# Projection dealt in four slots a tile and one slot behind each exchange, lifts one slot into the gap, and 1024 padding rows in the gathered table

## What was changed

A tile has four slots in place of five. Behind each exchange one slot is dealt, where it was one and two in turn. ScalarE lifts the keys behind one slot of the gap in place of two. The statistics of a tile are taken 27 slots ahead in place of 31. The padding entries point to 1024 rows of zeros in place of one, spread by lane and column; the rows are written by one DMA early in the first stage, and the edge loads now also wait for a GpSimd iota that fills the padding columns.

```diff
-DUMMY = NT * P
+DUMMY, ZROWS = NT * P, 1024
...
-        table_d = dram("table", [DUMMY + 1, TW], F32)
+        table_d = dram("table", [DUMMY + ZROWS, TW], F32)
...
-        PIECES, BATCH = 5, 5
+        PIECES, BATCH = 4, 5
         SLOTS = PIECES * NT + 7
-        LANE, GAP, EARLY, BUCKETS = 18, 3, 2, 16
-
-        def dealt(step):
-
-            return 1 + step % 2
-
-        def phase_slots(steps):
-            return GAP + sum(dealt(e) for e in range(steps))
+        LANE, GAP, EARLY, BUCKETS = 18, 3, 1, 16
...
         def first_sync(sp):
             sp.wait_ge(S("edges_cleared"), 1)
+            sp.wait_ge(S("pad_cols_set"), 1)
...
-            sp.dma_start(table_d[DUMMY:DUMMY + 1, :], zeros[0:1, 0:TW]).then_inc(S("cleared"), 16)
+            sp.dma_start(table_d[DUMMY:DUMMY + ZROWS, :].rearrange("(j p) c -> p j c", p=P),
+                         zeros[:, 0:TW].unsqueeze(1).to_broadcast([P, ZROWS // P, TW])).then_inc(S("cleared"), 16)
...
         def first_pool(pool):
+            pool.iota(col_t[:, HEAD // P:SW], pattern=[[1, P]], base=DUMMY, channel_multiplier=7).then_inc(S("pad_cols_set"), 1)
             pool.iota(iota_i[:, :], pattern=[[1, P]], base=0, channel_multiplier=0)
+            pool.iota(pad_col[:, :], pattern=[[1, P]], base=0, channel_multiplier=P)
...
                 turn_all(rows_ps, turn_t[first_turn if k == 8 else 0], "rows_turned")
-                slots(phase_slots(k - 7))
+                slots(GAP + k - 7)
                 pe.wait_ge(S("to_cols"), k - 7)
                 turn_all(cols_ps, turn_r[(k - 8) % 2], "cols_turned")
-                slots(phase_slots(7))
+                slots(GAP + 7)
...
-                i = tile_at(s, -31)
+                i = tile_at(s, -27)
                 if i is not None:
                     stats(i)
...
-            v.memset(col_t[:, HEAD // P:SW], DUMMY).then_inc(S("edges_cleared"), 1)
...
+            o(v.tensor_scalar(pad_col[:, :], pad_col[:, :], ZROWS - 1, None, ALU.bitwise_and))
+            dve.wait_ge(S("v_steps"), o.n)
+            o(v.tensor_scalar(pad_col[:, :], pad_col[:, :], DUMMY, None, ALU.add))
...
-            o(v.tensor_scalar(pad_key[:, :], pad_key[:, :], 13, DUMMY, ALU.logical_shift_left, ALU.bitwise_or))
+            o(v.tensor_scalar(pad_key[:, :], pad_key[:, :], 13, None, ALU.logical_shift_left))
+            dve.wait_ge(S("v_steps"), o.n)
+            o(v.tensor_tensor(pad_key[:, :], pad_key[:, :], pad_col[:, :], ALU.bitwise_or))
...
-                    exchange(turn_t[turn], of, *parts(1 << j), dealt(6 - j))
+                    exchange(turn_t[turn], of, *parts(1 << j), 1)
```

More of the change, by code:

```diff
@@ L61, in build @@
     assert (E + NBK * 127) // P <= USED <= GT <= SW and 0 < REST <= G and ROWS6 < PAD0 and (2 * N + NE * 127) // P <= MT
+    assert P - 1 + 7 * (P - 1) < ZROWS and DUMMY + ZROWS <= 8192
     ctx = ExitStack()
@@ L130, in build @@
         pad_on = take(1, P)
+        pad_col = take(1, P, I32)
         pad_n, pad_count = take(1, 1, I32), take(1, 1)
@@ L686, in first_scalar @@
                 last.then_inc(S("rows_lifted"), 1)
-                slots(phase_slots(k - 7) - EARLY)
+                slots(GAP + k - 7 - EARLY)
                 T = turn_t[0]
@@ L693, in first_scalar @@
                 a(halves(T[:, 512:SW], 64, 1), halves(cols_ps[:, 512:SW], 64, 1), ACT.Copy).then_inc(S("cols_lifted"), 1)
-                slots(phase_slots(7) - EARLY)
+                slots(GAP + 7 - EARLY)
             slots(SLOTS)
@@ L795, in first_vector @@
             slots = Slots(piece)
-            v.memset(row_t[:, HEAD // P:SW], LAST_KEY - 63 * P)
-            v.memset(col_t[:, HEAD // P:SW], DUMMY).then_inc(S("edges_cleared"), 1)
+            v.memset(row_t[:, HEAD // P:SW], LAST_KEY - 63 * P).then_inc(S("edges_cleared"), 1)
             v.memset(ones[:, :], 1.0).then_inc(S("ones_ready"), 1)
@@ L959, in first_vector @@
                     w = SW if D < P else 6 * P
-                    lift(to[:, 0:w], rows_ps[:, 0:w], *parts(D), dealt(0))
+                    lift(to[:, 0:w], rows_ps[:, 0:w], *parts(D), 1)
                 elif D == 2 * P:
                     lift(to, rows_ps, lambda x: x[:, 512:640], lambda x: x[:, 768:896], 0)
-                    lift(to, rows_ps, lambda x: x[:, 0:256], lambda x: x[:, 256:512], dealt(0))
+                    lift(to, rows_ps, lambda x: x[:, 0:256], lambda x: x[:, 256:512], 1)
                 else:
-                    lift(to, rows_ps, lambda x: x[:, 0:384], lambda x: x[:, 512:896], dealt(0))
-                of, turn, step = to, 1, 0
+                    lift(to, rows_ps, lambda x: x[:, 0:384], lambda x: x[:, 512:896], 1)
+                of, turn = to, 1
                 while D > 1:
-                    D, step = D // 2, step + 1
+                    D //= 2
                     to = turn_r[turn]
                     if D < P:
-                        exchange(to, of, *parts(D), dealt(step))
+                        exchange(to, of, *parts(D), 1)
                     elif D == P:
                         o(v.tensor_copy(to[:, 768:896], of[:, 768:896]))
-                        exchange(to[:, 0:768], of[:, 0:768], *parts(D), dealt(step))
+                        exchange(to[:, 0:768], of[:, 0:768], *parts(D), 1)
                     else:
@@ L977, in first_vector @@
                         exchange(to, of, lambda x: x[:, 512:640], lambda x: x[:, 768:896], 0)
-                        exchange(to, of, lambda x: x[:, 0:256], lambda x: x[:, 256:512], dealt(step))
+                        exchange(to, of, lambda x: x[:, 0:256], lambda x: x[:, 256:512], 1)
                     of, turn = to, 1 - turn
@@ L985, in first_vector @@
                 of, turn = turn_t[0], 1
-                lift(of, cols_ps, *parts(64), dealt(0))
+                lift(of, cols_ps, *parts(64), 1)
                 for j in range(5, -1, -1):
```

## What the kernel has to compute

```python
xn = _layernorm(x)
h = xn @ W_layer.T + b_layer                      # projected rows
a1, a2 = (h @ w_a1.T + b_a1)[:, 0], (h @ w_a2.T + b_a2)[:, 0]
v = leaky_relu(a1[row] + a2[col], 0.01)           # row = src, col = dst: 106250 edges
ev = exp(v - segment_max(v, row)[row])
att = ev / segment_sum(ev, row)[row]
gnn = segment_sum(att[:, None] * h[col], row)     # each edge reads row col of h
# mix, on the same xn
q, k, v = split(xn @ W_qkv + b_qkv)               # q and k less their mean
k2, q2 = k * k / sum(k * k), q * q / sum(q * q)   # then l2-normalised over rows, over channels
t2 = q2 @ (k2.T @ v) / sqrt(N)
mix = (v + t2) @ W_out + b_out
x = x + gnn + mix
x = x + ffn(_layernorm(x))                        # top 2 of 8 experts
```

## The kernel as it stood

| | before |
|---|---|
| median of 3 runs | 2767.6 us |
| profiled execution, its own time | 2769.59 us |
| its span | 2767.9 us |
| PE busy | 2252.9 us (81%) |
| DVE busy | 1798.7 us (65%) |
| ACT busy | 1281.9 us (46%) |
| POOL busy | 1132.8 us (41%) |
| mean granted TensorE clock | 0.864 of full speed |

### Its profile

How to read it: one execution, slowest core, us unless ns; L and a number is a source line. 1 busy time by engine, 2 the same in 40 slices (tenths; PEclk the granted TensorE clock), 3 DMA queues, 4 the chain that set the end, 5 groups by cost and what they waited for, 6 DMA issues and landing times.

```text
span 2767.9 us, 47065 instructions
## 1 busy us (share of the span) xinstructions
PE 2252.9 (81%) x12468; PEld 1836.9 (66%) x12485; DVE 1798.7 (65%) x6067; ACT 1281.9 (46%) x3812; POOL 1132.8 (41%) x1159
## 2 busy tenths in 40 slices
PE   3799847888778787877788777542999999999998
PEld 2566636666556666655556555331999999999997
DVE  8677747777777777777777777553555555555553
ACT  7666645555555555555555555441222222222222
POOL 0000046666666666666666663255122222121112
PEclk7999957888888878798888888555999999999999
DMA  2344323344444343443344335564122222222221
GB/s 81 110 119 136 99 78 105 108 111 111 112 111 110 103 111 108 110 111 104 107 112 111 103 100 53 176 196 144 30 35 36 34 35 35 36 36 36 36 36 28
DMA packets 148308, 245.62 MB, mean 89 GB/s; under 512 B 27873, under 2 KB 107618, under 8 KB 147286
## 3 DMA queue, kind: packets, MB, share of 16 engines
q0 software_dynamic: 62352, 142.72, 22.9%
q1 hardware_dynamic: 85702, 99.93, 12.2%
HBM read 182.39 MB, written 60.15 MB: 88 GB/s over the span
## 4 chain that ended last, share of the span: by engine, by line
PE 52%; issue 17%; DVE 14%; another core or an unknown queue 6%; ACT 4%; DVEq 4%; POOL 1%; DMA 1%; SPq 0%; ACTq 0%; POOLq 0%
PE psum L1703 19%; PE psum L1189 10%; PE psum L1736 10%; PE psum L515 3%; DVE arena L1288 3%; PE psum L1180 3%; DVEq L1307 3%; PE psum L1197 2%; PE psum L494 1%; DVE arena L1299 1%; DVE arena L1332 1%; ACT arena L586 1%; DVE arena L1271 1%; DVE arena L1362 1%
## 5 line engine op out<-in xcount | busy, mean ns | idle before, releaser
L1140 POOL DMA_INDIRECT arena<-table,arena x878 | 847.5, 965 | 510.5 <-issue 232.2
L1189 PE MATMUL psum<-arena 128*128 128x257 f32 x1756 | 656.7, 493 | 260.4 <-issue 143.4
L1189 PEld LDWEIGHTS psum<-arena 128*128 128x128 f32 x1756 | 345.0, 230 | 471.3 <-issue 361.7
L1288 DVE SCALAR_TENSOR_TENSOR arena<-arena,psum 128x257 f32 x878 | 420.8, 479 | 214.8 <-remote 108.9
L1703 PE MATMUL psum<-arena 128*128 128x128 f32 x4620 | 552.1, 275 | 0.6 <-ACT arena L1758 0.6
L1703 PEld LDWEIGHTS psum<-arena 128*128 128x128 f32 x4620 | 542.5, 192 | 6.7 <-issue 0.9
L1840 POOL DMA_INDIRECT out<-arena x105 | 163.1, 1554 | 667.0 <-ACT arena L1765 617.1
L1216 ACT ACTIVATE arena<-arena 128x128 f32<-128x128 bf16 x880 | 280.9, 390 | 111.9 <-DVE arena L1302 71.7
L1736 PE MATMUL psum<-arena 128*128 x1260 | 290.5, 379 | 0.8 <-ACT arena L1765 0.8
L1229 ACT ACTIVATE arena<-arena 128x128 f32<-128x128 bf16 x880 | 281.2, 391 | 7.1
L1180 PEld LDWEIGHTS psum<-arena 128*128 128x128 f32 x1760 | 256.2, 217 | 26.8 <-issue 20.7
(11 more groups left out here) (338 smaller groups left out, 2935.7 us busy)
## 6 DMA issues: line engine op xcount, KB each, us to landing
mix_inputs<-arena SPq DMA_DIRECT2D x147, 128.0 KB
arena<-table,arena POOLq DMA_INDIRECT x878
arena<-expert_in SPq DMA_DIRECT2D x105, 129.0 KB
arena<-in_x SPq DMA_DIRECT2D x98, 128.0 KB
arena<-mix_inputs SPq DMA_DIRECT2D x49, 256.0 KB
arena<-in_w SPq DMA_DIRECT2D x6, 1364.0 KB
out<-arena SPq DMA_DIRECT2D x50, 128.0 KB
table<-arena SPq DMA_DIRECT2D x49, 129.0 KB
```

The costliest lines, as they stand in the source:

```text
L1140: pool.indirect_dma_start(rows_in[j][:, q * TW:(q + 1) * TW], None, table_d[:, :], bass.IndirectOffsetOnAxis(ap=col_all[:, t:t + 1], axis=0))\
L1189: mm(psum[4 + q][:, 0:C + 1], weight[b][:, q * P:(q + 1) * P], rows_in[g][:, q * TW:q * TW + C + 1], start=True, stop=True).then_inc(S("pr ...
L1288: v.scalar_tensor_tensor(here, here, alpha[(j - 5) % RING][:, q:q + 1], psum[4 + q][:, 0:C + 1], ALU.mult, ALU.add).then_inc(S("acc_done"), 1)
```

## A guess before measuring

TensorE was taken to set the pace in the sort with projection. Gains of 12 (wait covered), 2 (lifts) and 1 (padding) less 1 (added steps) made 14 us, shaded to 12: 2756 us, range 2741 to 2770.

## Measured

The kernel now needs 0.65% more time.

Over 10 runs each, the changed kernel took 2790.4 us (median; 2785.06 to 2797.56) and the kernel before 2773.95 us (2767.24 to 2777.18). The ratio is 1.0065, with a 95% interval of 1.0053 to 1.0078: the change costs 16.5 us by the medians and 18 us by the ratio. The profiled executions span 2788.9 and 2767.9 us, 21.0 us apart.

A forecast was written before the change was run, and what follows sets the result against it.

The forecast's parts named there:

- The step that failed: Sort with projection: gram matmuls cover TensorE's 24.3 us wait for the lift of the turned tile; about 12 us kept.
- That VectorE would take over: Sort with projection: VectorE's chain of dependent exchanges, nearly as long, takes over, so only about half of 24.3 us is kept.
- The 25 us of TensorE's idle time: Sort with projection: at most TensorE's idle 19 us of 208, scaled to the stage's 270 us, can go.
- Lifts: Sort with projection: lifting a slot earlier may give VectorE 2 us in the gaps.
- Padding: Last gathered tiles: one-row reads are dearer but mostly hidden, 1 us gained; added VectorE steps and iota cost about 1 us.
- The adverse case that the prediction named: Long phases: blocked ScalarE and one slot per exchange starve TensorE, idle up 5% of 270 us, about 2781 us; slower: 0.12.

## Review

### Why the prediction was wrong

The forecast was 2756 us, 12 us less than the 2767.6 us known then, with a range of 2741 to 2770 us; the kernel took 2790.4 us, 16.5 us more than the kernel before by the medians and 18 us by the ratio.

**The main cause: the gram matmuls came to wait for ScalarE.** They need kn and kn2, ScalarE's scaled and scaled-and-squared k. With four slots a tile, ScalarE runs five operations, the last of them the kn2 of the tile before, between the end of one tile's q and k matmuls and the gram matmuls that stand next on TensorE; with five slots it was two. TensorE has about 1.1 us of other work there (h and two turns) and stood 0.9 us a tile: its waits for kn2 from 83 us to the end of the merges rose from 8.4 us in 38 times to 36.1 us in 40. When kn and kn2 were moved ahead of the wait for the new k and nothing else was touched, the wait fell to 0.2 us (from 83 to 352 us), the gather began 8.0 us sooner, and the ratio to the kernel before fell from 1.0065 (1.0053 to 1.0078) to 1.0041 (1.0027 to 1.0055). Those intervals overlap; clear of the noise are two comparisons within the same rounds: 2741.72 against 2752.45 us, the latter with the late kn2 and the lifts of the keys put back, and, with the slots dealt nearly as before, 2743.23 against 2759.32 us, 16.1 us for the order alone. So the order explains 8 of the 18 us by which the gather began late, and with the slots dealt nearly as before it is worth 16 us. When the lift of q2 and kn were made one slot later in the kernel before, it grew by 25 us, a ratio of 1.0094. ScalarE works through its program in order, as the trace shows: kn, whose input VectorE had ready at 179.16 us, ran only at 180.88 us in the changed kernel, while ScalarE stood idle for 2.68 us, until 180.25 us, for the k of the next tile. The Trainium skill says so too, in "PSUM — Partial Sum Buffer", section "Engine vs sequencer instructions": the queues of ScalarE, VectorE and GpSimd are strictly first in, first out. The trace agrees.

**The step that failed.** The prediction said that the gram matmuls, falling between a tile's turns and its q and k matmuls, would cover TensorE's wait of 24.3 us for ScalarE's lift of the turned tile out of PSUM, and that 12 us of this would be kept. The first half of the step was right: that wait left the list altogether. (The 24.3 us were those of the weight loads; the matmuls themselves waited 17.9 us there, of which 13.2 us lay in the merges.) But it took the gram matmuls as work that is ready at its new place. Their own operand comes from ScalarE, and the lags modulo four put it behind the wait for the newest q and k. Counted as waits of the matmuls alone, 21.6 us before (8.4 for kn2, 13.2 for the lifted tile) became 36.1 us. The order was only worked out on TensorE; the same arithmetic on ScalarE (lags 0, 4, 8 and 8 in one slot, 5 and 9 in the next) would have shown it.

**That VectorE would take over was right in part.** With kn and kn2 ahead, TensorE could do a tile in 4.51 us where it sets the pace, against 5.36 us before, but the merges up to the last columns still took 258.7 us against 257.2 us before, and TensorE then waited 32.4 us for VectorE's exchanges. The 25 us of TensorE's idle time, which the prediction took as the most that could go, were thus no estimate of a gain. But VectorE did not set the pace alone: it was idle for 51 us of the 208 us from 138 to 346 us both there and in the kernel before, and waited 57.2 us for h, against 37.9 us before. Part of that is the clock: TensorE's granted clock, full from 138 to 346 us in the kernel before, was at half for 17 us between 154 and 302 us, four times, each time at or near the end of a wait of 2.2 to 2.9 us for the exchanges. That is an estimated 8.5 us of TensorE's work, and the prediction had no term for it.

**The tiles at the ends.** The prediction left out how many tiles fall outside the middle, that is, ahead of the merges and into their last columns. The merges began 3.9 us later (88.3 against 84.4 us) and the last columns took 16.6 us against 10.4 us, as 2.5 tiles in place of 1.4 were left for them. That is where 10 of the 18 us appear, but dealing the tiles back did not save them: with kn and kn2 ahead and slots moved from both ends to the middle, the last columns fell to 10.2 us and the gather began only 1.5 us sooner, as the middle grew in turn, and with ScalarE's order as changed the middle grew by 12.7 us for 6.1 us saved. In these runs a tile was paid for wherever it was dealt, and more where the gram wait was in it.

**Lifts.** The prediction counted 2 us for lifting the keys one slot earlier. VectorE's waits for these lifts did shrink, from 22.1 to 6.2 us, but with the lifts put back in the changed kernel they were still 8.1 us, the merges up to the last columns took the same 265.2 us, and the whole kernel 1.0075 of the kernel before. So the kernel neither lost nor gained by it that could be measured.

**Padding.** The 1024 padding rows were counted as 1 us gained in the gather and 1 us spent on preparing them. Alone on the kernel before, they gave 1.0009 (0.9999 to 1.0019), with the gather beginning 1.7 us later, in a profile from another chip: right in size. From 1670 to 1700 us, with 20 gathers issued in each, the DMA share fell from 0.85 to 0.31 in the changed kernel, and the whole gather took 1343.2 us against 1342.9 us. Its DMA time was hidden, as VectorE's unchanged busy time had suggested.

**The adverse case that the prediction named**, TensorE starved of normalised tiles with 5% more idle time, had the direction and nearly the difference (13.5 us), but that is luck, by another path: ScalarE does starve TensorE, whose idle time grew by 14 us in 208, but of kn2 and not of normalised tiles.

**What stays open.** With kn and kn2 ahead the changed kernel is still 0.3 to 0.4% slower than the kernel before. Of its 10 us at the start of the gather, some 1.7 us go with the padding; the rest lies mostly at the ends. The waits for the exchanges point to the dealing of one slot behind each exchange, and the falls of the clock to a cost of their own, but no run changed VectorE's dealing alone or kept the clock up. The later start of the merges is in part read from the traces. The first turn begins 4.9 to 5.3 us after the last of ScalarE's passes that count the edges by node, which ends at 79.5 us in the kernel before and at 83.1 us in the changed one, both with 18 slots ahead of the merges and with 14. With 18, ScalarE is busy 63.5 us up to there (61.3 us before); with 14 it is busy less, 60.3 us, but stands 6.5 us for the norms of the rows that VectorE computes, in place of 1.3 us.

### What to carry to other kernels

When work is dealt to several in-order engines by lags and slots, changing the number of slots a tile changes the order on every engine at once. Write out one period of each engine, and for each wait count the operations that stand on the producing engine between its own last wait and the result: an operation that was ready early must not stand behind a wait for a newer tile. And take the room for a gain from the chain that runs through both engines, not only from the idle time of the busiest.

### What the runs showed of the hardware

The idle time of TensorE that a profile lists ahead of a matmul can be less than what the wait costs. With the gram wait removed the tiles came from 5.74 to 4.51 us apart, 1.23 us, where the matmuls had listed 0.99 us and the weight loads at the same place 1.21 us. In the kernel before the two waits of a tile, for kn2 and for the lifted tile, list 0.44 us on the matmuls (0.18 and 0.26) and 1.05 us on the loads, and the tiles there were 0.85 us further apart than 4.51 us:

```profile
214.15 0.73 PEld L494 LDWEIGHTS psum<-arena 128*128 128x128 f32 x4 [0.56 <-issue]
...
217.14 0.10 PEld L513 LDWEIGHTS psum<-arena 128*128 128x128 bf16 x1 [0.49 <-ACT arena L632]
```

So in these two kernels the idle time of the loads was within 0.2 us of the cost, and nearer than that of the matmuls.

TensorE's clock was at half for 3.4 to 6.8 us at a time in the middle of the merges of the kernel with kn and kn2 ahead, each time from the end of a wait of 2.2 to 2.9 us or just before it; four q and k matmuls then took 3.62 us in place of 1.88 us. Other waits of that kernel had no such fall, and in the kernel before the clock was full from 88 to 344 us. Faster work between longer waits can thus lose part of its gain; here that is an estimate and no run isolates it.

Gathering from one row of HBM many times took more DMA time than from 1024 rows: 0.85 of the engines' time from 1670 to 1700 us at 76 GB/s in the kernel before, 0.31 at 89 GB/s in the changed one, with the same 20 gathers issued in each. Doing away with it gained the kernel nothing that could be measured.

```profile
1670.00:1700.00 30.00, 20.57 (x97) 15.44 (x98) 19.79 (x80) 15.60 (x51) 18.94 (x20) 0.86 0.85 76
```

```profile
1670.00:1700.00 30.00, 20.73 (x98) 15.54 (x98) 19.79 (x82) 16.76 (x54) 18.86 (x20) 0.83 0.31 89
```

The first is the kernel before, the second the changed one, in the columns of the stretches above. Both lie at the end of the gather, where the tiles are nearly all padding; in the changed one, which runs 18 us later, the share is 0.31 from 1690 to 1720 us as well, with 20 gathers issued.
